# A scan phase reorganised: convolution on TensorE, the norm two blocks ahead, steps of four channel tiles of one sequence

### What is the reference?

```python
xn = layernorm(layernorm(h)) * n1w + n1b
x_gcn = xn @ gcn_w + gcn_b + conv7(xn)              # 192 -> 192, 7 taps
xm, z = split(xn @ m_in_w)                          # 384 channels each
xm = silu(causal_conv4(xm) + m_conv_b)              # depthwise, 4 taps
dt, B, C = split(xm @ m_xproj_w, [12, 28])          # 12, 16 and 16 columns
dt = softplus(dt @ m_dt_w + m_dt_b)
h[t] = exp(dt[t] * A) * h[t-1] + dt[t] * B[t] * xm[t]   # 384 x 16 states
y = (sum over the 16 states of h[t] * C[t] + m_D * xm) * silu(z)
x_mamba = y @ m_out_w
gate = sigmoid(x_gcn @ gate_gcn_w + x_mamba @ gate_mamba_w + biases)
out = (gate * x_gcn + (1 - gate) * x_mamba) @ out_w + out_b
h = h + layernorm(out + layernorm(h)) * n2w + n2b
```

### What does the change do?

The change rewrites the scan phase's layout and schedule; the other phases compute what they did.

- **A step is four channel tiles of one sequence.** The 1024 columns of a step are now four sets of 32 channels with the 256 tokens of one sequence. ACT needs four exps of 255 columns a step for two of 510 (each set of channels has its own rates). `state_sum` is four matmuls of 256 columns, each into another quadrant of 32 output rows of bank 4. dt and u are stored in DRAM in that order (two DMAs for each tile and tensor, for one) and read back with one DMA of 512 KB for two of 256 KB.
- **Four steps on POOL, not six**, at 5, 8, 13 and 16. On these the decays go to an SBUF buffer, `spare`, not to PSUM; their scan therefore reads both operands from SBUF. The other 20 steps alternate between the two PSUM pairs, and a spare step's decays are issued one step earlier than they were.
- **The 4-tap convolution moves to PE.** Its taps are multiplied into four shifted copies of the input weights once, at the start of the phase (`wcx`), so that `conv_in` makes 18 matmuls where `in_proj` made 6, and ACT's silu reads PSUM with the bias. `conv_dve` is gone.
- **The norm runs two blocks ahead**, and its small arithmetic leaves DVE: `var_c_act`, `nb_c_act`, `var_o_act`, `nb_o_act` on ACT.
- **PE units are spread.** `mamba_out` and the gate go through bank 7 one half at a time; z is projected at steps 20, 21 and 0; `CONV_AT` and the new `GCN_AT` place the convolutions.
- ACT's exp and ln use one table set, loaded by hand once a block; softplus is four instructions; the gate's halves are copied and tanh runs once. `y_dve` comes right after the scans of steps 8, 16 and 0, ahead of the product. POOL's parts of the back move by one to four steps. Buffers are shared anew (`spare` lies in rows of `u`, `gate` in `xnC`).

The core of the diff:

```diff
-ON_POOL = (3, 7, 11, 15, 19, 23)
-GCN_AT = {11: 2, 14: 2, 15: 2, 16: 1, 17: 2, 18: 2, 19: 2, 20: 2, 21: 2, 22: 1, 23: 1}
+ON_POOL = (5, 8, 13, 16)
+SPARE = (5, 8, 13, 16)
+GCN_AT = {16: 4, 17: 1, 18: 4, 19: 2, 21: 2, 22: 3, 23: 3}
+CONV_AT = {4: 4, 5: 1, 6: 4, 8: 3, 10: 3, 11: 3}
+def decay_home(k):
+    return 4 if k in SPARE else 2 * (sum(n not in SPARE for n in range(k)) % 2)
+        quarter = lambda v, s: v[:, s // SPB, (s % SPB) * SEQ:(s % SPB + 1) * SEQ]
+        spare = front_rows[:, 4:6, :]
+        u_row = lambda f: front_rows[:, (4, 5, 3)[f], :]
...
+        def conv_in(pe, i, j, a, b):
+            for n in range(a, b):
+                f, r = divmod(n, CTAPS + CTAPS // 2)
...
+                k, tap = (0, r) if r < CTAPS else (1, 2 * (r - CTAPS))
+                last = nc.tensor.matmul(ps[:, 5 + f, :], wcx[:, r, f * P:(f + 1) * P], xnT[j][0:P, k, :, tap:tap + SEQ],
+                                        start=(r == 0), stop=(r == CTAPS + CTAPS // 2 - 1))
...
-            for s in range(2):
-                r = 32 * ((2 * q + s) % 4)
-                last = nc.tensor.matmul(ps[r:r + 32, 4, :], fold[:, :], hb[k % HRING][:, s, :],
+            t0 = q % SPB * SEQ
+            for s in range(4):
+                last = nc.tensor.matmul(ps[32 * s:32 * s + 32, 4, t0:t0 + SEQ], fold[:, :], quarter(hb[k % HRING], s),
                                         start=(m == 0), stop=(m == GROUPS - 1))
...
+        def decay_buf(k):
+            b = decay_home(k)
+            return spare if k in SPARE else ps[:, b:b + 2, :]
...
+            buf = decay_buf(k)
+            for s in range(4):
+                c = s * GROUPS * DT3 + (q // SPB) * GROUPS + m
+                last = nc.scalar.activation(quarter(buf, s)[:, 1:SEQ], quarter(dtb[q % 2], s)[:, 1:SEQ],
                                             ACT.Exp, scale=nega[:, c:c + 1])
...
+        def nb_c_act(act, i, j):
+            act.wait_ge(rs_c.sem, rs_c.at(i))
+            nc.scalar.activation(nrsC, rsC[j][:, 1, :], ACT.Copy, scale=-1.0).then_inc(nrs_c.sem, 1)
+            act.wait_ge(nrs_c.sem, nrs_c.at(i))
+            for t in range(TPB):
+                last = nc.scalar.activation(nbC[:, t:t + 1], mvC[:, t, 0:1], ACT.Identity, scale=nrsC[:, t:t + 1])
...
+        def body_act(act, i, j, front=True, back=True, front2=True):
             for k in range(STEPS):
+                ahead = k + DA_AHEAD
+                if ahead < STEPS:
+                    if ahead not in SPARE:
+                        decay(act, i, ahead)
+                    if ahead + 1 in SPARE:
+                        decay(act, i, ahead + 1)
+                elif front:
+                    decay(act, i + 1, ahead - STEPS)
...
                 if k == 11:
                     if front:
                         xm_silu_act(act, i + 1, 1 - j)
+                    z_silu_act(act, i)
                     if back:
                         tanh_act(act, i - 1)
+                    exp_ln_table(act)
+                    if front:
                         low_act(act, i + 1)
...
+        def body_dve(dve, i, j, front=True, back=True, front2=True):
             for k in range(STEPS):
                 scan_dve(dve, i, j, k)
+                if k in (8, 16):
+                    y_dve(dve, i, j, k // 8 - 1)
+                if back and k == 0:
+                    y_dve(dve, i - 1, 1 - j, 2)
+                if k not in ON_POOL:
+                    product_dve(dve, i, j, k)
+                if front2 and k == 20:
+                    norm_c(dve, i + 2)
...
+            V.tensor_tensor(wcx[:, 0:CTAPS, :], wcx[:, 0:CTAPS, :], cwb, ALU.mult)
```

More of the change, by code:

```diff
@@ L544, in store @@
             sp.sem_inc(s_alone, 1)
[L545 removed]
+            for src, dst, ready in ((sp1[:, f, :], dts, None), (u_row(f), us, u_kept)):
                 if ready is not None:
@@ L1448, in decay @@
             q, m = divmod(k, GROUPS)
-            b = 2 * (k % 2)
-            before = (k - DA_AHEAD) % STEPS
+            before = decay_before(k)
+            ib = i if before < k else i - 1
             if before in ON_POOL:
-                if k >= DA_AHEAD:
-                    act.wait_ge(scan.sem, scan.at(i, before + 1))
-                else:
-                    act.wait_ge(scan.sem, scan.at(i - 1, before + 1))
-            else:
-                product_done(act, i, k - DA_AHEAD)
-            if first or before not in ON_POOL:
-                reset(act, b)
@@ L1460, in decay @@
[L1460 to L1465 removed]
+                act.wait_ge(scan.sem, scan.at(ib, before + 1))
+            else:
+                product_done(act, ib, before)
@@ new lines, in decay @@
+            if k == SPARE[0]:
+                for f in range(2):
+                    act.wait_ge(stored[f].sem, stored[f].at(i))
+            if k == SPARE[0] or before not in ON_POOL:
+                reset(act, k)
+            if m == 0:
+                act.wait_ge(dt_spread[q % 2].sem, dt_spread[q % 2].at(i, 16 * (q // 2 + 1)))
+            buf = decay_buf(k)
+            for s in range(4):
+                c = s * GROUPS * DT3 + (q // SPB) * GROUPS + m
+                last = nc.scalar.activation(quarter(buf, s)[:, 1:SEQ], quarter(dtb[q % 2], s)[:, 1:SEQ],
@@ L1469, in xn_act, with nb_o_act @@
+        def nb_o_act(act, i):
+            act.wait_ge(rs_o.sem, rs_o.at(i))
+            nc.scalar.activation(nrsO, rsO, ACT.Copy, scale=-1.0).then_inc(nrs_o.sem, 1)
+            act.wait_ge(nrs_o.sem, nrs_o.at(i))
+            for t in range(TPB):
+                last = nc.scalar.activation(nbO[:, t:t + 1], mvO[:, t, 0:1], ACT.Identity, scale=nrsO[:, t:t + 1])
+            last.then_inc(nb_o.sem, 1)
         def xn_act(act, i, j, tiles):
@@ L1831, in front_dve @@
             norm_c(dve, i)
-            nb_dve(dve, i, j)
-            for f in range(DT3):
-                conv_dve(dve, i, j, f)
             for f in range(2):
```

528 lines of the change are left out of this document (276 added, 252 removed).

### What did one profiled run look like?

How to read it: one execution, slowest core, us unless ns; L and a number is a source line. 1 busy time by engine, 2 the same in 40 slices (tenths; PEclk the granted TensorE clock), 3 DMA queues, 4 the chain that set the end, 5 groups by cost and what they waited for, 6 DMA issues and landing times. The chain is left out here.

```text
span 3512.1 us, 45024 instructions
## 1 busy us (share of the span) xinstructions
PE 2845.4 (81%) x12060; PEld 1612.5 (46%) x12061; DVE 2009.4 (57%) x3188; ACT 1398.5 (40%) x2445; POOL 1997.7 (57%) x1133
## 2 busy tenths in 40 slices
PE   4679999847877887787878787878766669999998
PEld 3557777611222221222212221222125669999998
DVE  2212332249789878888898888888847721111111
ACT  1212222235555555455545454455423323333332
POOL 5401111137788877887779777877857733333333
PEclk8869999958888888888888888888875589999999
DMA  4300000023213321223213221222213367776675
GB/s 118 94 14 14 13 13 13 10 78 111 94 49 102 102 92 62 98 90 102 84 66 102 93 99 48 98 95 81 76 50 109 103 159 162 162 162 163 163 164 117
DMA packets 182580, 318.20 MB, mean 91 GB/s; under 512 B 29828, under 2 KB 84765, under 8 KB 182278
## 3 DMA queue, kind: packets, MB, share of 16 engines
q1 hardware_dynamic: 153734, 285.28, 26.8%
q0 software_dynamic: 28800, 32.40, 5.0%
HBM read 245.60 MB, written 59.48 MB: 87 GB/s over the span
## 5 line engine op out<-in xcount | busy, mean ns | idle before, releaser
L778 POOL TENSOR_TENSOR arena<-arena 128x1024 f32<-128x1024 f32 x336 | 787.0, 2355 | 150.5 <-PE ps L1260 150.5
L1879 DVE TENSOR_TENSOR_SCAN ps<-ps,arena 128x1024 f32<-128x1024 f32 x288 | 658.5, 2286 | 222.7 <-ACT ps L1464 210.7
L1260 PE MATMUL ps<-arena,fold 128*32 128x512 f32 x1536 | 465.3, 693 | 343.6 <-DVE arena L1870 194.2
L1464 ACT ACTIVATE ps<-arena,nega 128x510 f32<-128x510 f32 x768 | 492.0, 673 | 24.6 <-DVE arena L1879 17.3
L708 POOL DMA_INDIRECT out_dram<-arena x136 | 212.0, 1559 | 466.2 <-DMA out_dram<-arena 233.0
L1205 PE MATMUL ps<-arena,wconv 128*96 128x512 f32 (+1 forms) x704 | 413.7, 706 | 2.1 <-DVE arena L1820 2.1
L959 PE MATMUL ps<-arena 96*128 96x128 f32 x3264 | 388.2, 276 | 0.0
L959 PEld LDWEIGHTS ps<-arena 96*128 96x128 f32 x3264 | 384.0, 193 | 0.0
L1260 PEld LDWEIGHTS ps<-arena,fold 128*32 128x32 f32 x1536 | 61.8, 115 | 676.2 <-issue 403.8
L1885 DVE TENSOR_TENSOR arena<-ps,arena 128x1024 f32<-128x1024 f32 x288 | 352.6, 1224 | 11.0
L1405 ACT ACTIVATE arena<-ps 128x768 f32<-128x768 f32 x136 | 110.2, 810 | 453.9 <-PE ps L959 453.9
(11 more groups left out here) (250 smaller groups left out, 4436.7 us busy)
## 6 DMA issues: line engine op xcount, KB each, us to landing
arena<-w_dram SPq DMA_DIRECT2D x136, 576.0 KB, 4.6
arena<-dt_scratch SPq DMA_DIRECT2D x192, 256.0 KB, 3.0
arena<-u_scratch SPq DMA_DIRECT2D x192, 256.0 KB, 3.5
arena<-bc_scratch SPq DMA_DIRECT2D x120, 256.0 KB, 3.7
arena<-slots_scratch SPq DMA_DIRECT2D x136, 97.0 KB, 3.3
dt_scratch<-arena SPq DMA_DIRECT2D x48, 256.0 KB, 3.6
u_scratch<-arena SPq DMA_DIRECT2D x48, 256.0 KB, 4.1
out_dram<-H SPq DMA_DIRECT2D x16, 384.0 KB, 2.6
```

The source lines that it names most:

```text
L778: nc.gpsimd.tensor_tensor(hb[k % HRING], ub[q % 2], Bb[j][m].unsqueeze(1).broadcast_to([P, 2, BT]), ALU.mult)\
L1260: last = nc.tensor.matmul(ps[r:r + 32, 4, :], fold[:, :], hb[k % HRING][:, s, :], start=(m == 0), stop=(m == GROUPS - 1))
L1464: last = nc.scalar.activation(ps[:, b + s, :].rearrange("p (s t) -> p s t", s=SPB)[:, :, 1:SEQ], dtb[q % 2][:, s, :].rearrange("p (s t) -> ...
L1879: V.tensor_tensor_scan(out=buf if k in ON_POOL else da, data0=da, data1=buf, initial=0.0, op0=ALU.mult, op1=ALU.add).then_inc(scan.sem, 1)
```

### How fast was the old version?

| | |
|---|---|
| median of 3 runs | 3507.34 us |
| profiled execution | 3513.94 us |
| its span | 3512.1 us |
| first scan of block 0 starts | 762.53 us |
| last scan of block 15 starts | 2574.04 us |
| PE, DVE, ACT, POOL busy over the span | 81%, 57%, 40%, 57% |
| granted PE clock, mean | 0.861 |

### Faster or slower?

Change in run time: -3.9%.

The changed kernel takes 3368.56 us (median of 4 runs, 3367.34 to 3372.14), the kernel before, run beside it, 3508.28 us (3504.86 to 3509.96): a ratio of 0.9605, 95% interval 0.9588 to 0.9621. That is 140 us less, where the forecast was 194 less. It is faster, and inside the range of 3190 to 3450 us, but 56 us above the 3313 us named.

A forecast was written before the change was run, and what follows sets the result against it. DVE with its waits for ACT bounds the kernel before (113.2 us a block), POOL the changed one (87.5 + 9.1 + 3.1 = 99.7): 216 us less over 16 blocks, 22 more around the loop, -194, so 3313 us; range 3190 to 3450 us.

The forecast's parts named there:

- the sum's own case: Whole kernel: port conflict as summed, 3265 to 3370 us, 97 to 103 us a block, chance 0.50.
- POOL's own work: POOL per block: two products of 2.35 us go, 92.2 to 87.5 us; four pieces with a repeated operand cost nothing.
- The port: Four scans a block with both operands in SBUF: POOL can do nothing during each, 4 x 2.28 = 9.1 us.
- The sign I gave: Sign of being right, on POOL: its products still take 2.35 us.
- POOL's remaining waits: POOL per block: wait for PE (8.7 us) goes; half of the 6.2 us for gate and variance stays, 3.1 us.
- POOL is the bound: Scan loop: POOL with port and waits sets the block at 99.7 us; DVE has 98.2 us with its waits for ACT.
- the port decides: Scan loop: the step thought to decide was contention of two-SBUF-operand scans on DVE with POOL, 9.1 us a block.
- y not waiting: Sign of being right, on DVE: y follows its scan and does not wait.
- ACT, PE and the sums: Per block: ACT 69.8 us, PE 91.6 us at a clock no lower than 0.86; a state sum 0.62 us.
- No conflict: Rival on the port: scans read SBUF for both operands without stopping POOL, 93 us a block, 3206 us; chance 0.20.
- Waits on DVE: Rival on DVE: ACT stays late and each spare scan loses a product's length, 107.3 us a block, 3435 us; chance 0.17.
- Quadrants that don't overlap: Slower rival on PE: a state sum takes 1.8 us, PE bounds at 119.9 us a block, 3636 us; chance 0.08.

The follow-up runs named there:

- e1: Changed kernel without the SBUF buffer spare, so the four scans whose product POOL takes read decays from PSUM again: 3324.52 us, ratio 0.9451.
- e3: Changed kernel with PE issuing the output projection one state sum earlier, ahead of the sum of step 16: 3321.89 us, ratio 0.9446.
- e2: Changed kernel with SP issuing u's spread ahead of dt's instead of behind it: 3367.17 us, ratio 0.9580.
- e7: Changed kernel with the edits of e1 and e3 together (all decays from PSUM, output projection early): 3323.64 us, ratio 0.9474.
- e12: e8 with the SBUF buffer spare back, so again four scans with two SBUF operands: 3274.05 us, ratio 0.9318.
- e8: e7 plus u's spread ahead of dt's on SP and, on ACT, the norm ahead of the copy of z's last third: 3248.89 us, ratio 0.9267.
- e13: e8 with the first third of y one step later on DVE: 3239.00 us, ratio 0.9219.
- e4: Changed kernel with DVE taking the first third of y behind scan 9 instead of scan 8: 3367.56 us, ratio 0.9579.
- e9: Changed kernel with a third of the channel convolution on PE left out (six matmuls): 3366.46 us, ratio 0.9609.
- e6: Changed kernel with all four matmuls of a state sum into one quadrant, adding up over four steps left out: 3527.43 us, ratio 1.0059.

### Why was the prediction right or wrong?

The direction and the range held, and 3368.56 us lies at the very edge of the 3265 to 3370 us given to the sum's own case; the sum missed by 54 of its 194 us, and nearly all of the miss is in the loop: 170 us for 216, around it +18.9 and +4.4 for +17 and +5.

*POOL's own work* was right: 87.5 forecast. Measured, (453.1 - 18.1) / 5 = 87.0 us; four pieces with a repeated operand cost nothing (2353 ns for 2356).

*The port* was right in mechanism and size: 9.1 us a block forecast on POOL. Measured, 18.1 / 5 = 3.6 us of products that stand and 24.5 / 5 = 4.9 us of waits for the scans: 8.5. Not all of that is the port's, as POOL waits 1.9 us a block for the same four scans in e1, without it. The Trainium skill's rule (SBUF — State Buffer, Who interferes with whom) that whoever comes second blocks until the other is done fits both sides: the scan of 1141.23 waited for L847, the next product for the scan; where it didn't hold is told in the last section. On DVE the four scans cost (67.3 - 20 x 2.28) / 5 = 4.3 us more; I had bounded that and put it at nothing on top. The sign I gave, that POOL's products stay at 2.35 us, was wrong: two products a block stand, and the record shows the standing as a longer product.

*The step that failed* is POOL's remaining waits, put at 3.1 us a block (half of 6.2). Measured: u's spread 2.5, norm and output variance (8.1 + 7.3) / 5 = 3.1, gate 1.4: 7.0. So 87.0 + 8.5 + 7.0 = 102.5 us for 99.7, which is the missing time. (That work and waits of one engine add up to the block proves nothing of a bound: they do on every engine.) Of the 7.0 us, the spread was costed at nothing ("SP: nothing"): I counted issues, but not that u's spread stands in SP's list behind dt's, which waits for ACT. And the waits for variance are DVE's wait for the output projection handed on: a state sum that PE's list puts ahead of the projection waits for POOL's product of step 16, and I had priced no wait there. e3 takes that one link away and lands at 3321.89 us, 9 us from the forecast.

*That POOL is the bound* was wrong as a reason. A wait taken from POOL brought nothing (e2), and without the port's 8.5 us a block takes 99.9 us all the same (e7 against e3). Only when the orders of PE, SP and ACT no longer hold it back does POOL's sum come out as the block (e12: 97.2, where 96.6 was forecast for POOL with the port but without other waits). So "the port decides" fails too: its net price is 44 us in the changed kernel, nothing once the output is early (e3 against e7) and 25 us in e12 against e8.

*y not waiting* was wrong: 3.4 us a block, for a sum that stands behind the gate on PE. It was harmless in the changed kernel (e4).

*ACT, PE and the sums* held: decays 0.458 us for 0.42, ACT 67.6 us for 69.8, PE 87.0 for 91.6 at 0.91, a sum 0.64 us for 0.62 at a granted clock of 1.00 (1.08 us at 0.50, the lower of the two levels, and 82.4 / 120 = 0.69 over the five blocks), DVE's idle time before scans 5.0 us a block.

*The rivals.* No conflict, 3206 us: e7, without a conflict, takes 3324, so it failed by the same links; with them gone (e8, e13) 3249 and 3239. Waits on DVE, 107.3 us a block: DVE did get new waits, 8.0 us a block for PE (0.5 before) and 4.3 of standing, but its wait for ACT fell from 12.7 to 5.0. Quadrants that don't overlap: the sum was sized right (1.8, measured 1.91) and the kernel is slower, but 3527 us for 3636, since PE took less for its other work than I gave it: 109.6 - 24 x 1.91 = 63.8 us a block at a granted clock of 0.98, where the rival had 119.9 - 24 x 1.8 = 76.7.

*Open:* which link sets steps 4 to 13 in the changed kernel. It isn't u's spread, y's wait or PE's convolution alone (e2, e4, e9); each time other waits grew. Cuts in pairs there were not tried. Nor does a run undo the convolution's move, the two fewer steps on POOL or the norm's lead one at a time, so what each of them brings of the 140 us is not shown.

### What carries over to other kernels?

A sum for the busiest engine is a floor, not a forecast: where each engine's queue waits for the next one's, follow one piece of work from hand-over to hand-over, and ask at each what stands ahead of it in that queue. Two cures on the same link don't add (44 and 47 us gave 45), and a cure that is worth nothing can be worth some 10 to 26 us once another link is gone, so measure again after each. A spare buffer on a shared port must bring more than the port takes.

### What did the runs show of the hardware?

In the changed kernel the port mostly goes over at the end of the instruction in flight, not at the end of a run of them: of 64 scans with two SBUF operands, 63 lasted at most 4.33 us, that is the rest of one POOL product and 2.28. One lost to more (DVE and POOL):

```profile
1350.54 2.35 POOL L847 TENSOR_TENSOR arena<-arena 96x1024 f32<-96x1024 f32 x1
1352.37 7.29 DVE L1970 TENSOR_TENSOR_SCAN arena<-arena 128x1024 f32<-128x1024 f32 x1
1352.85 4.67 POOL L819 TENSOR_TENSOR arena<-arena 128x1024 f32<-128x1024 f32 x2
```

Two more products went first, though they started after the scan did. It is not rare elsewhere: in e6, 24 of 64 such scans took 5.26 to 5.76 us, more than one product and a scan (2.35 + 2.28), in e12 five of 64 took 5.09 to 7.32, and of the five L1804 in the stretch before the change, three lasted 4.57 to 5.83 us and two 1.22. So the Trainium skill's rule on the port, cited above, does not hold here without exception: in each of these at least one POOL instruction that started after DVE's went ahead of it. What decides between the two cases is open. I had taken the 5.83 us of the earlier trace rows for the rule, and neither case is one. The standing is booked as busy time on either engine, so a view of waits doesn't show it: only a mean well above that of the same shape does.

Four matmuls in four column quadrants took 0.64 us for 1.91 one after the other, a factor of 3.0, not 4. The granted clock was 0.98 in e6, where PE paused for 14 us in a stretch of 562, and 0.91 in the changed kernel, where it paused for 79 us in 514.
